# A state-space and mixture-of-experts kernel: preparation and ending steps get their own places among the scans

### What is the reference?

```python
# first half: a selective scan (16 states for each of 256 features)
xc, z = split(x @ W_in.T)
xs = silu(conv3(xc))                    # taps at t-1, t, t+1
dt = softplus((xs @ W_x.T)[..., :64] @ W_dt.T + b_dt) + 1e-5
s  = exp(-exp(A_log) * dt) * s + B * dt * xs       # for each t
y  = (Cp @ W_C.T) * s.sum(-1) + D_param * xs
x1 = x + layernorm((y @ W_out.T) * silu(z))
# second half: 8 experts, top 2 by a softmax gate, and a shared expert
h  = layernorm(x1)
out = sum over the token's 2 experts of weight * (gelu(h @ W1 + b1) @ W2 + b2)
out = out + gelu(h @ sW1 + sb1) @ sW2 + sb2
x1 + layernorm(out)
```

### What does the change do?

Each step of `post` and `prep` now has its own scan at which it is taken (`POST_AT`, `PREP_AT`; 27 and 25 steps, some sharing a place), where before the steps were spread evenly up to scan 27. The counts of calls for `pairs` are lists by chunk (`CALLS` while no routed group is listed, `BUSY` afterwards). A group's bias, weighing, scatter and store get other delays in scans, a turned tile is followed by three calls of nothing and not two, and the decays are written 7 scans ahead and not 8. `finishing` is advanced at every piece from the third on, not at every second one. `TABLE_REST` and the count of 4 after `ids` leave the values as they were.

```diff
-AHEAD = 8
+TABLE_REST = ((2, 2), (2, 2))
+AHEAD = 7
+POST_AT = [1, 1, 2, 3, 4, 5, 6, 6, 8, 8, 12, 13, 13, 14, 14, 14, 18, 19, 19, 21, 23, 23, 24, 24, 24, 25, 26]
+PREP_AT = [-3, -1, -1, -1, 1, 3, 4, 5, 7, 8, 8, 9, 12, 16, 16, 16, 16, 18, 19, 19, 19, 19, 20, 21, 22]
+CALLS = [26, 29, 29, 28, 26, 26, 26, 26]
+BUSY = [58, 58, 58, 64, 68, 60, 55, 63]
...
         if groups[n][0] != "s":
-            later(0 if direct else 3, "biased", n, g)
-            later(1 if direct else 4, "weighed", n, g)
+            later(0 if direct else 2, "biased", n, g)
+            later(1 if direct else 6, "weighed", n, g)
         elif direct:
             say("down_out", n, g)
         else:
-            later(3, "down_out", n, g)
+            later(5, "down_out", n, g)
...
-            later(3 if direct else 6, "scatter", n)
+            later(3 if direct else 9, "scatter", n)
         elif groups[n][1] < LATE:
-            later(2 if direct else 5, "store", n)
+            later(2 if direct else 7, "store", n)
...
                     yield from turn(taken[0] - 1)
-                    yield
-                    yield
+                    for _ in range(3):
+                        yield
...
-        first = FIRST_PREP if i else 0
-        want = min(n_prep, -(-n_prep * (k + 1 - first) // (LAST_PREP + 1 - first)))
+        want = sum(k >= at for at in PREP_AT) if i else min(n_prep, -(-n_prep * (k + 1) // (LAST_PREP + 1)))
...
-            if k >= FIRST_POST:
-                want = min(n_post, -(-n_post * (k + 1 - FIRST_POST) // (LAST_POST + 1 - FIRST_POST)))
-                part(behind, want - done_post)
-                done_post = max(want, done_post)
+            want = sum(k >= at for at in POST_AT)
+            part(behind, want - done_post)
+            done_post = max(want, done_post)
...
-                calls = 58 if listed[0] else 26
+                calls = BUSY[i] if listed[0] else CALLS[i]
...
-        if n >= 2 and n % 2 and (whole or chunk < LATE or ("s", chunk, int(chunk < NC - 1)) in summed):
+        if n >= 2 and (whole or chunk < LATE or ("s", chunk, int(chunk < NC - 1)) in summed):
             part(final, 1)
             done += 1
```

More of the change, by code:

```diff
@@ L349, in route @@
             if not past[0]:
-                yield
-                yield
+                for _ in range(TABLE_REST[r][n % 2]):
+                    yield
             elif n % 2:
@@ L356, in route @@
             say("ids", n)
-            for _ in range(4):
+            for _ in range(4 if r < NR - 1 else 4):
                 yield
```

### Where does the old version spend its time?

One profiled execution on the slowest core, in us unless ns is written; L12 is line 12 of the kernel. 1 busy time (PEld: TensorE's weight loads), 2 busy tenths in 40 slices (PEclk: granted clock), 3 DMA queues, 4 the chain that ended last, 5 costly groups with the idle time before them and its releaser, 6 DMA issues. The chain is left out here.

```text
span 1171.5 us, 15569 instructions
## 1 busy us (share of the span) xinstructions
PE 1023.2 (87%) x4732; PEld 825.7 (70%) x4732; DVE 657.3 (56%) x1150; ACT 642.7 (55%) x1240; POOL 673.1 (57%) x658
## 2 busy tenths in 40 slices
PE   7677497877967968988989899999999999999994
PEld 4323175656745646767768788889999999998883
DVE  7898999899998897987985414000110000001044
ACT  5776778887686786776683342323333333332343
POOL 0755967769489988689785237643333333333223
PEclk9798598888987988999989999999999999999997
DMA  6610110202002007142452279398999988885162
GB/s 197 243 36 1 36 36 19 72 1 90 1 18 73 2 19 247 41 108 73 128 170 69 82 230 260 61 277 227 336 352 330 302 272 274 274 266 159 21 195 96
DMA packets 142276, 166.84 MB, mean 142 GB/s; under 512 B 26456, under 2 KB 127088, under 8 KB 142048
## 3 DMA queue, kind: packets, MB, share of 16 engines
q1 hardware_dynamic: 126512, 147.12, 38.6%
q0 software_dynamic: 15680, 18.72, 8.3%
HBM read 139.46 MB, written 26.77 MB: 142 GB/s over the span
## 5 line engine op out<-in xcount | busy, mean ns | idle before, releaser
L1929 POOL TENSOR_TENSOR Ssum<-Ssum,S 128x512 f32<-128x512 f32 x217 | 274.2, 1296 | 71.6 <-DVE S L1470 70.5
L1243 PE MATMUL psum<-w,hT 128*128 128x256 f32 x1136 | 252.0, 379 | 1.7 <-DVE y L1620 1.4
L1243 PEld LDWEIGHTS psum<-w,hT 128*128 128x128 f32 x1136 | 213.6, 190 | 30.6 <-DVE y L1620 1.7
L1979 POOL DMA_INDIRECT acc_d<-y,ID x71 | 113.4, 1597 | 209.3 <-ACT y L1826 104.5
L1210 PE MATMUL psum<-XT,w 128*128 128x256 f32 x800 | 182.0, 384 | 8.4 <-issue 3.3
L1771 ACT ACTIVATE A<-dts,nea 128x512 f32<-128x512 f32 x245 | 167.7, 718 | 30.2 <-DVE S L1470 24.2
L1210 PEld LDWEIGHTS psum<-XT,w 128*128 128x128 f32 x800 | 152.7, 192 | 33.0 <-issue 5.6
L1431 DVE TENSOR_TENSOR psum<-us,psum 128x512 f32<-128x512 f32 x234 | 149.3, 683 | 33.9 <-PE psum L1116 33.6
L1470 DVE TENSOR_TENSOR_SCAN S<-A,carry,psum 128x512 f32<-128x512 f32 x120 | 148.1, 1263 | 0.0
L1826 ACT ACTIVATE y<-psum,ID 128x256 f32<-128x256 f32 x71 | 29.8, 470 | 211.5 <-DVE psum L1605 211.5
L1243 PE MATMUL psum<-s,hT 128*128 128x256 f32 x512 | 132.9, 414 | 6.5 <-ACT hT L1832 6.5
(11 more groups left out here) (185 smaller groups left out, 1264.2 us busy)
## 6 DMA issues: line engine op xcount, KB each, us to landing
w<-W SPq DMA_DIRECT2D x92, 1024.0 KB, 7.1
bb<-b SPq DMA_DIRECT2D x46, 128.0 KB, 8.1
xnb<-x SPq DMA_DIRECT2D x16, 256.0 KB, 3.0
Xr<-x SPq DMA_DIRECT2D x16, 256.0 KB, 4.5
x_d<-gb SPq DMA_DIRECT2D x8, 512.0 KB, 2.9
xn_d<-nb SPq DMA_DIRECT2D x8, 512.0 KB, 3.1
X<-x_d SPq DMA_DIRECT2D x16, 256.0 KB, 8.6
ACC<-acc_d SPq DMA_DIRECT2D x16, 256.0 KB, 5.4
```

The lines of the kernel that those rows point to most:

```text
L1243: t = eng.matmul(bank(g)[:, 256 * k:256 * k + 256], hT[n % 2][:, f, 128 * k:128 * k + 128], w[:, f, :], start=f == 0, stop=f == 7)
L1929: eng.tensor_tensor(to, to, of, ALU.add).then_inc(nsum, 1)
L1979: eng.indirect_dma_start(acc_d, bass.IndirectOffsetOnAxis(ap=ID[:, col, 1:2].bitcast(u32), axis=0), y[n % NY][:, k, :], None, compute_op=A ...
```

### What were the times without the change?

| what | before |
|---|---|
| median time | 1173.02 us |
| profiled execution, its own time / span | 1173.32 / 1171.5 us |
| TensorE busy (matmul) | 1023.2 us, 87% |
| VectorE busy | 657.3 us, 56% |
| ScalarE busy | 642.7 us, 55% |
| GpSimd busy | 673.1 us, 57% |
| mean granted clock | 0.926 |
| first and last start of a scan | 34.6 and 637.8 us |
| DMA, mean over the span | 142 GB/s |

### What happened to the run time?

Change in run time: -1.8%.

The kernel after takes 1151.51 us, the median of 6 runs from 1149.36 to 1153.47, beside 1172.91 us for the kernel before on the same chips. The ratio is 0.9815, with a 95% interval from 0.9805 to 0.9825, so 21.4 us less. The profiled execution's span is 1151.7 us, where it was 1171.5.

What follows compares the result with a forecast made beforehand. VectorE was taken to set the pace early in the scans, with gaps in both VectorE and TensorE in late chunks. From 1173 us, 6 us (scan stage) and 6 us (end) came off: 1161 us, between 1147 and 1172.

Steps and rivals of the forecast that it cites:

- The end: After the last sum: only the last half chunk's own chain must follow; residual at most 8 us earlier, 6 counted.
- The scan stage: During the scans: new places and delays win 6 us of VectorE's 33.6 us of waiting for the spread matmuls.
- The stage after the scans then keeps its length up to its last matmul.: Behind the scans: about the same number of expert pieces run beside the scans, so the time to the last matmul stays.
- The strongest way to the other side: Later weighing holds its accumulator, moving roughly 15 us of matmuls behind the scans: 1176 us; chance of slower overall 0.11.
- What counted for nothing: In the scans: later decays remove most of ScalarE's 20.7 us buffer wait, which isn't VectorE's, so no gain counted.

### Why was the prediction right, and which of its terms missed?

The forecast was 1161 us, between 1147 and 1172, and the kernel took 1151.5 us (ratio to before 0.9815, interval 0.9805 to 0.9825). The direction and the range held; the gain was 21.4 us and not 12.

**The main cause.** Three stretches of the program became shorter, and they make up the whole difference of the profiled spans, 19.8 us (0.3 us are lost again at the very end): the last scan ends 9.3 us earlier (at 629.7 us instead of 639.0), the expert groups behind it take 2.8 us less (513.0 instead of 515.8), and the last residual follows the last matmul after 4.7 us and not 12.8. The first is idle time of VectorE, which beside the scans was busy for 535.7 us before and 535.0 us after; its wait for the matmuls that spread a row over the partitions fell from 33.6 to 17.2 us. The new places alone win 5.7 of the 6.4 us of chunks 5 and 6. In chunk 7 the places need the new delays beside them, as otherwise a long pass of ScalarE comes ahead of a copy that TensorE waits for, and VectorE behind it (94.1 us with the old delays, 84.9 with the new ones). The second is 4.1 us less idle time of TensorE and a full clock from 640 to 670 us (1.00, before 0.94), against some 3.5 us of matmuls more, an estimate for two pieces of up projection; it needs a count of pieces beside the scans that leaves enough routed work behind them. The third, and with 8.1 us nearly as large as the first, is the final steps at every piece: with these alone the kernel was 7.4 us faster.

**The end: right in mechanism, counted 2 us too small.** The prediction said that only the last half chunk's own chain has to follow the last sum, that this could give 8 us, and counted 6 of them, the other 2 being left for crowding on VectorE and ScalarE. The stretch from the last matmul to the last residual shrank by 8.1 us. With the final steps of the change alone the same 4.7 us were measured, and the whole kernel was 7.4 us faster (ratio 0.9926, interval 0.9898 to 0.9954). There was no crowding to subtract for.

**The scan stage: right in kind, too small, and won in another way than argued.** The prediction counted 6 us of VectorE's 33.6 us of waiting for the spread matmuls. The wait fell to 17.2 us, but other waits grew, and the last scan came 9.3 us earlier: chunks 5 and 6 gave 6.4 us, chunk 7 5.6, and chunk 8 lost 2.9. The places of the steps give the first part by themselves: with nothing but the places, chunk 7 began at 463.1 us instead of 469.3 (462.7 with the whole change). Yet that kernel was slower as a whole, 1181.5 us beside 1174.5. In chunks 7 and 8, where routed groups run beside the scans, the places alone cost 8.6 us more than before; in chunk 7 VectorE waited 12.8 us there for the matmuls that turn a tile of tokens, where it had been 7.0. One part of what the delays and counts had to put right is known. A pair's gelu takes ScalarE 6.3 us with its two table loads. In the kernel with the whole change except its delays this pass stood ahead of the copy that the next chunk's projection needs; TensorE waited 6.4 us for that copy, VectorE then 10.3 us for TensorE, and chunk 7 took 94.1 us. In the whole change the copy precedes the gelu and chunk 7 takes 84.9 us. With only that order turned round, TensorE waited 6.6 us there and chunk 7 took 90.0 us. The order cost nothing where TensorE had other work listed in between: with the places alone the gelu stood ahead of the copy too, TensorE had down projections to issue, and its next matmul on the copy had no wait. What shortened chunk 7 against the kernel before (90.5 us), whose copy stood ahead of the gelu already, wasn't isolated; the traces show that VectorE's idle time in it fell from 17.8 to 12.3 us, and that the longest gap between two spread matmuls beside its second gelu pass went from 12.2 to 6.2 us.

Of a table load the Trainium skill, page "ScalarE: Activation LUTs", section "What ACT_TABLE_LOAD costs", says that each change of function set costs about 1283 ns and a drain of about 1380 ns on top. The trace agrees on the first (1.28 us for each load) and shows no second: in the kernel without the delays the load began 0.02 us after the activation ahead of it ended, and the gelu 0.01 us after the load. The measurement decides, and by it a gelu pass costs 6.3 us.

**The step that failed: "The stage after the scans then keeps its length up to its last matmul."** The prediction gave as its reason that about the same number of expert pieces would stand beside the scans. The stage became 2.8 us shorter although it had two pieces more. That is small here, but the step left a term out: besides the matmuls that are left, the length holds what TensorE waits for and the clock it gets, here 6.4 us of idle time before and 2.3 after. Near 770 us TensorE comes to the last routing round, whose token lists need the last chunk's gate logits, 24 list scatters and then the loads of experts. In the kernel before the logits came 51.7 us after the last scan and TensorE waited 1.3 us for an expert's bias. With the places alone they came after 61.8 us, and TensorE waited 7.4 us. With everything except the delays they came after 65.9 us, and it waited 2.0 us for rows and then 8.0 us for a bias; the granted clock was 0.91 from 760 to 790 us and 0.86 from 790 to 820, where both were 1.00 in the kernel before and in the whole change. In the whole change the logits come after 38.3 us and there is no such wait.

**The strongest way to the other side had its sign wrong.** The prediction feared that later weighing would push about a tile of matmuls behind the scans and so cost 15 us. Two up projection pieces did move there (138 left behind the scans, not 136), and the stage behind the scans still became shorter. The opposite is what costs: with the old delays, 134 up and 141 down pieces were left and the kernel took 1181.95 us; with 13 calls fewer in the last chunk and the very same delays, 138 and 142 were left and it took 1161.67 us. So, by the ratios to before, 20 of the 29 us that the kernel lost without its delays came from pieces taken too early, and not from the delays as such. In the profiled executions chunk 8 took 90.8 us and not 84.2, and the stage behind the scans up to the last matmul 526.4 us and not 513.4, with TensorE idle for 16.1 us and not 2.7 and its clock partly at the lower level. The other 8 us agree with chunk 7, 94.1 us against 84.9.

**What counted for nothing was rightly left out.** The prediction said that ScalarE's 20.7 us of waiting for the scan that frees a buffer weren't VectorE's and gave them no share. They fell to 6.9 us. With the decays 8 scans ahead again they were 27.9 us, and the ratio to before was 0.9829 (0.9805 to 0.9854) beside 0.9815, no difference that can be told. ScalarE's waits there cost VectorE nothing that shows: its wait for the spread matmuls stayed at 17.3 us.

**Still open.** What the new counts of calls in the other chunks are worth was not tried, nor the places of the ending steps without those of the preparation. Why the last gate logits come 13 us sooner behind the scans than in the kernel before (38.3 us, not 51.7) was not isolated either. The sum of the parts is known by stretch, not by each of the some seventy numbers of the change.

### What carries over to other kernels?

When work without a deadline fills gaps beside a paced stage, look for the point behind the stage where the filler runs out: a piece taken early is worth nothing once the next batch isn't ready, and here four up pieces and one down piece, some 9 us of matmuls by an estimate (32 matmuls, four pieces, take 6.9 us), cost 20 us. Put an engine's long indivisible pass (here 6.3 us of gelu and table loads) behind the short copies that another engine's next steps wait for, and after any change of places look at that order again, since a change of one delay moves every later piece. Read the end of a kernel as the chain that must follow the last matmul, and take everything else from behind it; where that chain is in the trace already, its gain could be taken at full size here (8 us predicted as the most, 8.1 measured).

### What did the runs show of the hardware that wasn't expected?

An idle stretch of a few microseconds in TensorE's work cost more than itself. With the places alone, TensorE waited 7.4 us for an expert's bias, from 775.2 to 782.7 us, and from 778 to 787 us the granted clock was 0.50, 1.2 GHz; from 760 to 777 us and from 788 to 820 us it was 1.00. TensorE was busy for 4.3 of these 9 us, so by an estimate the lower level added some 2 us to the 7.4. In the kernel before, the wait at that place was 1.3 us and the clock stayed at 1.00 from 760 to 790 us; with the final steps alone it was 3.7 us, and the clock was 0.94 in the same window.

The scans of chunk 2 took 69.9, 70.0, 71.6 and 73.1 us in profiled executions of four kernels that share their program up to there, with granted clocks of 0.750, 0.749, 0.732 and 0.709 in that stretch. So up to 3 us in this stretch of a single trace say nothing about a change, and the whole time's interval has to carry such a difference. Later stretches repeated more closely: chunks 5 and 6 together took 156.4 to 156.9 us in the same four.
